# Attention steps of three quads put ahead of whole convs, copies spread over the direct branch, pads cleared later, direct product two chunks ahead of the attended one

## What was changed

For the first three quads the attention steps get later slots, nearly all even, so they stand ahead of a whole conv; "trans" of half 0 stays in slot 5 of its quad, the last quad keeps its slots, and its write of PA ("keep") stands two slots behind the last conv's "den". The first part of a conv now has its ten groups on the high part and the second part the five on the low part (FIRST). VectorE makes the two high copies, then evicts OV, then makes the two low copies. In the direct branch the eight copies of convs 0 and 1 stand one behind each VTb eviction, instead of four ahead of the first and four ahead of the last. The gather of quad q - 2 is issued one conv later. The memsets of the pads stand behind GpSimd's affine operations, and the waits for them move from ScalarE to SyncE and TensorE. The first projection of an image does the products with the high part of two chunks before those with the low part. In the finish the direct product runs two chunks ahead of the attended one, and ScalarE, VectorE and GpSimd take their parts in a matching order.

```diff
+DIRECT_COPIES = {1: (0, 0), 2: (0, 1), 3: (0, 2), 4: (0, 3), 5: (1, 0), 6: (1, 1), 7: (1, 2), 8: (1, 3)}
...
-FIRST = 8
+FIRST = 2 * TAPS
...
             steps = []
-            for q in range(QUADS):
-                steps += {5: [("trans", q, 0)], 6: [("trans", q, 1), ("kv", q, 0)], 7: [("kv", q, 1)], 8: [("sel", q, 0)],
-                          9: [("den", q, 0), ("p", q, 0)], 10: [("den", q, 1)]}.get(s - 2 * TY * q, [])
+            late = {0: (12, 10, 14), 1: (12, 10, 14), 2: (10, 9, 11)}
+            for q in range(QUADS - 1):
+                den0, sel, den1 = late[q]
+                steps += {5: [("trans", q, 0)], 6: [("trans", q, 1)], 8: [("kv", q, 0), ("kv", q, 1)], sel: [("sel", q, 0)],
+                          den0: [("den", q, 0), ("p", q, 0)], den1: [("den", q, 1)]}.get(s - 2 * TY * q, [])
+            q = QUADS - 1
+            steps += {5: [("trans", q, 0)], 6: [("trans", q, 1), ("kv", q, 0)], 7: [("kv", q, 1)], 8: [("sel", q, 0)],
+                      9: [("den", q, 0), ("p", q, 0)], 10: [("den", q, 1)]}.get(s - 2 * TY * q, [])
...
-                      3: [("norm", 0, 1), ("high", 0, 0), ("scale", last, 0)],
+                      3: [("norm", 0, 1), ("high", 0, 0), ("scale", last, 0), ("keep", last, 0)],
...
-                        if ty == 1 and q >= 2:
+                        if ty == 2 and q >= 2:
                             gather(pp, q - 2)
...
-                act.wait_ge(s_pad, (img + 1) * TY * RB * 3)
...
+                    normal_high(pp, 2)
+                    invert(pp, 3)
+                    if last_pair(img, pair):
+                        rstd(img * 2 + 3)
                     for d in range(NC):
...
                         act.activation(QAS[:, 0, d % 2, :], attended(d), ACT.Copy).then_inc(s_fah, 1)
-                        if 2 <= d + 1 < NC:
-                            normal_high(pp, d + 1)
                         if 3 <= d + 2 < NC:
-                            invert(pp, d + 2)
-                        if d == 1 and last_pair(img, pair):
-                            rstd(img * 2 + 3)
+                            normal_high(pp, d + 2)
+                        if 4 <= d + 3 < NC:
+                            invert(pp, d + 3)
...
-            def lower_rows(pp, n):
+            def shifted_rows(pp, n, h, low):
                 m = n % 2
+                to = {32: 0, 64: 96}[low]
                 dve.wait_ge(s_ct[m], (pp * (CONVS // 2) + n // 2 + 1) * 32)
-                for h in range(2):
-                    for to, low in ((0, 32), (96, 64)):
-                        V.tensor_copy(CT[to:to + 32, m, :, h, 0:NB * WP],
-                                      CT[low:low + 32, m, :, h, WP:(NB + 1) * WP]).then_inc(s_cth, 1)
+                V.tensor_copy(CT[to:to + 32, m, :, h, 0:NB * WP],
+                              CT[low:low + 32, m, :, h, WP:(NB + 1) * WP]).then_inc(s_cth, 1)
...
-                lower_rows(pp, 0)
                 for u in range(DU):
-                    if u == DU - 1:
-                        lower_rows(pp, 1)
                     dve.wait_ge(s_dt, pp * DU + u + 1)
                     if u >= 2:
                         dve.wait_ge(s_dkv, pp * DU + u - 1)
                     V.tensor_scalar(VTb[0:TP, u % 2, :, :, 0:32],
                                     PS[0:TP, DBANK[u % 2] + 1, :].rearrange("p (j g m) -> p j g m", j=4, g=4),
                                     MX[0:TP, 1, 1:2], None, ALU.mult).then_inc(s_dv, 1)
+                    if u in DIRECT_COPIES:
+                        n, j = DIRECT_COPIES[u]
+                        shifted_rows(pp, n, j // 2, (32, 64)[j % 2])
                 dve.wait_ge(s_dkv, pp * DU + DU)
...
-                        if what == "p":
+                        if what == "p" and q < QUADS - 1 or what == "keep":
...
                     if s % 2 == 1 and 2 <= n + 1 < CONVS:
-                        lower_rows(pp, n + 1)
+                        for low in (32, 64):
+                            shifted_rows(pp, n + 1, 0, low)
                     if s % 2 == 1 and n < CONVS and n % TY == 1:
                         q = n // TY
                         dve.wait_ge(s_conv, pp * CONVS + n + 3)
                             dve.wait_ge(s_at, pp * 2 * QUADS + 2 * q)
                         V.tensor_scalar(OV[:, :].rearrange("p (a b) -> p a b", a=2), PS[:, 2 * (n % 2):2 * (n % 2) + 2, :],
                                         SCA[:, 0:1], None, ALU.mult).then_inc(s_ev[1], 1)
+                    if s % 2 == 1 and 2 <= n + 1 < CONVS:
+                        for low in (32, 64):
+                            shifted_rows(pp, n + 1, 1, low)
                     if last_pair(img, pair) and s % 2 == 1:
                         e = n - STAT_SLOT
...
+                if last:
+                    variance(img * 2 + 3)
                 normal(pp, 2)
+                normal_low(pp, 2)
+                relu_q(pp, 4)
                 dve.wait_ge(s_fah, pp * NC + 1)
                 V.tensor_tensor(QAS[:, 1, 0, :], attended(0), QAS[:, 0, 0, :].bitcast(F32), ALU.subtract).then_inc(s_fal0, 1)
-                if last:
-                    variance(img * 2 + 3)
-                for c in range(1, NC + 3):
-                    d = c - 1
-                    if 4 <= c + 2 < NC:
-                        relu_q(pp, c + 2)
-                    if 2 <= d < NC:
-                        normal_low(pp, d)
-                    if 3 <= d + 1 < NC:
-                        normal(pp, d + 1)
+                for c in range(2, NC + 3):
+                    if 3 <= c + 1 < NC:
+                        normal(pp, c + 1)
                     if last and c == AHEAD_DVE:
                         chunk0(img + 1, 0)
                     d = c - 3
                             xs = rows(X[:, k, :], HB8 * bh, HB8, t)
                             V.scalar_tensor_tensor(out=xs, in0=PS[:, OBANK[d % 3] + k, :].rearrange("p (b w) -> p b w", w=W),
                                                    scalar=VEC[:, 7, k:k + 1], in1=xs, op0=ALU.mult, op1=ALU.add).then_inc(s_fin, 1)
+                    if c + 3 < NC:
+                        relu_q(pp, c + 3)
+                    if 3 <= c + 1 < NC:
+                        normal_low(pp, c + 1)
                     if last and c == 3:
                         affine_map(img * 2 + 3, 1.0)
...
-                    pe.wait_ge(s_lo1, img * NC + 2 * c + 2)
-                    for n in range(RB):
-                        ty, t, _ = unit(n)
-                        i = 0
-                        for k in range(KT):
-                            for a, b in SPLIT:
-                                last = MM_(PS[:, n, c * width:(c + 1) * width].rearrange("p (c b w) -> p c b w", c=2, w=W), W1[:, a, k, ty, :],
-                                           XN[:, 2 * c:2 * c + 2, b, k, :].rearrange("p c (b t w) -> p c b t w", t=RB, w=W)[:, :, :, t, :],
-                                           start=(i == 0), stop=(i == 3 * KT - 1))
-                                i += 1
-                        if c == NC // 4 - 1:
-                            last.then_inc(s_pj, 1)
+                    for b in range(2):
+                        if b == 0:
+                            pe.wait_ge(s_hi1, img * NC + 2 * c + 2)
+                        else:
+                            pe.wait_ge(s_lo1, img * NC + 2 * c + 2)
+                        for n in range(RB):
+                            ty, t, _ = unit(n)
+                            for k in range(KT):
+                                for a in ((0, 1), (0,))[b]:
+                                    last = MM_(PS[:, n, c * width:(c + 1) * width].rearrange("p (c b w) -> p c b w", c=2, w=W),
+                                               W1[:, a, k, ty, :],
+                                               XN[:, 2 * c:2 * c + 2, b, k, :].rearrange("p c (b t w) -> p c b t w", t=RB, w=W)[:, :, :, t, :],
+                                               start=((a, b, k) == (0, 0, 0)), stop=((b, k) == (1, KT - 1)))
+                            if c == NC // 4 - 1 and b == 1:
...
-                for d in range(NC + 1):
-                    if 3 <= d + 2 < NC:
-                        denominator(pp, d + 2)
-                    if d == 2 and last_pair(img, pair):
-                        pe.wait_ge(s_gvar, img * 2 + 3)
-                    if 2 <= d < NC:
-                        direct(pp, d)
-                    if d >= NC - 1 and last_pair(img, pair):
+                denominator(pp, 3)
+                if last_pair(img, pair):
+                    pe.wait_ge(s_gvar, img * 2 + 3)
+                direct(pp, 2)
+                for e in range(NC):
+                    if e >= NC - 2 and last_pair(img, pair):
                         pe.wait_ge(s_fln, pp * NC + NC - 1)
-                        chunk0(img + 1, d - NC)
-                    e = d - 1
+                        chunk0(img + 1, e + 1 - NC)
                     if e == 0:
                         pe.wait_ge(s_pa, (pp + 1) * QUADS)
```

(54 more changed lines are left out.)

## The program it belongs to

```python
# x: (16, 256, 64, 64); both layers are pre-activation residuals behind a group norm
x = x + layer0(gn(x))              # 4-head linear attention, RMS norms
x = x + layer1(gn(x))              # multi-scale linear attention

def layer1(x):
    qkv = conv1x1(x, w_qkv)                       # 256 -> 768 channels
    dw  = depthwise5x5(qkv, w_dw)                 # 768 channels, padding 2
    agg = grouped1x1(dw, w_pw)                    # 96 groups of 8 channels
    ms  = concat([qkv, agg], axis=1)              # 64 heads of 3*8 channels
    q, k, v = relu(q), relu(k), [v, 1]            # per head, over 4096 positions
    kv  = einsum('bhnd,bhne->bhde', k, v)
    out = einsum('bhnd,bhde->bhne', q, kv)
    out = out[..., :-1] / (out[..., -1:] + 1e-15)
    return batch_norm(conv1x1(out, w_proj))       # 512 -> 256
```

## The kernel as it stood

| | |
|---|---|
| median of 3 runs | 969.22 us (968.63 to 974.6) |
| profiled execution | 969.36 us, span 967.5 us on the slowest core |
| spans of the 8 cores | 953.7 to 967.5 us |
| PE busy | 775.7 us (80%) |
| DVE busy | 693.6 us (72%) |
| ACT busy | 454.7 us (47%) |
| POOL busy | 309.1 us (32%) |
| convs (L1582) | 183.3 us of PE, 5760 matmuls |
| CT copies (L1079) | 160.0 us of DVE, 192 copies |
| CT transfers (L526) | 96, median 4.1 us from issue to landing |

### Its profile

One profiled execution on the slowest core, in us unless ns is written; L12 is line 12 of the kernel. 1 busy time (PEld: TensorE's weight loads), 2 busy tenths in 40 slices (PEclk: granted clock), 3 DMA queues, 4 the chain that ended last, 5 costly groups with the idle time before them and its releaser, 6 DMA issues.

```text
span 967.5 us, 27077 instructions; the slowest of 8 cores (953.7 to 967.5 us)
## 1 busy us (share of the span) xinstructions
PE 775.7 (80%) x11810; PEld 451.9 (47%) x11810; DVE 693.6 (72%) x1076; ACT 454.7 (47%) x702; POOL 309.1 (32%) x331
## 2 busy tenths in 40 slices
PE   0688775988787998878798988498878799887877
PEld 0366333464344646434455743246434464634445
DVE  5899487658668755788887848765766875567676
ACT  0786574534336442222677748353533644322263
POOL 0769687001114200111487508800111420001142
PEclk9999796989999999999998979699999999999999
DMA  8032510216541022875156000021554102146506
GB/s 267 20 122 69 138 69 0 63 35 139 123 107 46 1 63 57 206 195 120 23 160 212 3 1 1 0 52 41 132 135 108 45 1 56 42 109 154 108 22 174
DMA packets 50469, 82.71 MB, mean 85 GB/s; under 512 B 5296, under 2 KB 33712, under 8 KB 49328
## 3 DMA queue, kind: packets, MB, share of 16 engines
q1 hardware_dynamic: 50352, 80.98, 33.4%
HBM read 31.06 MB, written 13.11 MB: 46 GB/s over the span
## 4 chain that ended last, share of the span: by engine, by line
PE 50%; DVE 19%; issue 10%; DMA 9%; SPq 6%; ACT 4%; POOL 3%; DVEq 0%; ACTq 0%; POOLq 0%
PE PS L1500 11%; PE PS L1582 9%; DMA CT<-QKV 6%; DVE CT L1079 5%; PE PS L1617 4%; PE PS L1684 3%; PE PS L1450 3%; PE PS L1434 3%; PE PS L1524 3%; SPq L498 3%; PE PS L1693 2%; PE PS L1421 2%; PE PS L1387 2%; SPq L526 2%; DMA QA<-OQ 2%
## 5 line engine op out<-in xcount | busy, mean ns | idle before, releaser
L1582 PE MATMUL PS<-CT,CW 64*32 64x512 f16 x5760 | 183.3, 386 | 23.9 <-DVE CT L1079 19.9
L1079 DVE COPY CT<-CT 32x2176 f16<-32x2176 f16 x192 | 160.0, 833 | 22.3 <-DMA CT<-QKV 17.0
L672 POOL TENSOR_TENSOR OQ<-OQ,DN 128x512 f32<-128x512 f32 x24 | 31.0, 1290 | 453.9 <-ACT DN L871 453.9
L1582 PEld LDWEIGHTS PS<-CT,CW 64*32 64x32 f16 x5760 | 80.2, 93 | 101.2 <-issue 50.8
L1500 PE MATMUL PS<-XN,W 128*128 128x512 f16 x528 | 115.3, 379 | 1.9 <-DVE QKV L1089 0.9
L1089 DVE SCALAR_TENSOR_TENSOR QKV<-PS,QKV 128x512 f16<-128x512 f32 x96 | 65.3, 690 | 49.1 <-ACT QKV L838 49.1
L838 ACT ACTIVATE QKV<-PS 128x512 f16<-128x512 f32 x96 | 56.9, 598 | 71.8 <-PE PS L1500 66.8
L1500 PEld LDWEIGHTS PS<-XN,W 128*128 128x128 f16 x528 | 51.2, 98 | 65.2 <-DVE QKV L1089 1.9
L1617 PE MATMUL PS<-QS_SPLIT,PA 128*128 128x512 f32 x192 | 52.0, 410 | 10.6 <-DVE QS_SPLIT L1187 10.6
L1434 PE MATMUL PS<-QS_SPLIT,PD 128*128 128x512 f32 x192 | 55.9, 427 | 4.3 <-DVE QS_SPLIT L1061 4.3
L564 POOL TENSOR_TENSOR CT<-QKV 128x512 f32<-128x512 f16 x32 | 38.7, 1225 | 54.0 <-DVE QS_SPLIT L1061 34.6
(11 more groups left out here) (175 smaller groups left out, 1523.2 us busy)
## 6 DMA issues: line engine op xcount, KB each, us to landing
CT<-QKV SPq DMA_DIRECT2D x96, 289.0 KB, 4.1
XN<-in_x SPq DMA_DIRECT2D x16, 512.0 KB, 6.3
X<-in_x SPq DMA_DIRECT2D x4, 2048.0 KB, 10.0
QA<-OQ SPq DMA_DIRECT2D x64, 128.0 KB, 4.2
out_y<-X SPq DMA_DIRECT2D x16, 512.0 KB, 4.0
CW<-wc_split SPq DMA_DIRECT2D x48, 160.0 KB, 4.1
WPA<-in_wpa SPq DMA_DIRECT2D x16, 128.0 KB, 4.3
wc_split<-CW SPq DMA_DIRECT2D x24, 80.0 KB, 1.8
```

Source lines behind the costliest of these rows:

```text
L1079: V.tensor_copy(CT[to:to + 32, m, :, h, 0:NB * WP], CT[low:low + 32, m, :, h, WP:(NB + 1) * WP]).then_inc(s_cth, 1)
L1582: last = MM_(PS[32 * g:32 * g + 32, 2 * m + R, :].rearrange("p (b w) -> p b w", w=W), CW[64 * R:64 * R + 64, n % CWR, g % 2, a, dx, :], mv ...
```

## A guess before measuring

In the conv stage TensorE waits for CT, 6.3 us from issue through two copies. Terms of 30 us (convs), 14 us (direct branch), 5 us (finish) and perhaps 1 us per image sum to 51, shaded to 48: 921 us, range 905 to 944.

## Timing with the edit

The kernel now needs 2.8% less time.

The changed kernel takes 943.11 us (median of 4 runs, 940.92 to 949.27) against 970.48 us for the kernel before in the same comparison: a ratio of 0.972, 95% interval 0.966 to 0.978. That is 27 us less, where 48 us less was forecast. Now and then the cores of one die run at a lower granted clock and the execution takes some per cent longer; all ratios here are of executions without that.

A forecast was written before the change was run, and what follows sets the result against it.

The forecast's parts named there:

- The direct branch: Direct branch: a copy after each VTb removes four 2.8 us waits, and perhaps 1 us of lower clock after it: 14 us.
- The conv stages: Conv stages: waits for CT copies and OV shrink, taking 7.5 of some 14 idle us per stage, four stages: 30 us.
- idle time removed is time gained: Conv stages: 7.5 of some 14 idle us per stage were taken as gain, 30 us over four stages.
- The headline of the change: Conv stages: two to three us of steps per gap beside whole convs should cover the 6.3 us beyond the first quad.
- The forecast's way to a slower kernel: Later gather holds SyncE's queue before each next CT transfer, postponed steps pile up: about 985 us; slower by over 1%: 0.03.
- The finish: Finish: the direct product of chunk 2, about 1.5 us, fills part of a 2.8 us wait four times: 5 us.
- The first projection: First projection of each image: with the high part first it may start 1 us earlier per image.
- the pads: Pad memsets: said to lie off the path, with no gain counted.

## Looking back

### Why the prediction was right on the direct branch and wrong on the convs

The change was forecast to take 48 us off, in a range of 905 to 944 us, and took 27 us off, 943.11 us: just inside the range, at its slow end. That it lies inside at all is luck: the bound is 0.9 us away, and one of the four runs, 949.27 us, lies outside. The main cause of the gain is the order of VectorE's work: the copies of CT no longer stand ahead of evictions that TensorE waits for. The kernel before with only the two copy reorderings has a ratio of 0.968, the whole change one of 0.967 on the same chip. In the profiled executions the direct branches fall from 63.6 to 47.7 us and the conv stages from 331.4 to 319.1 us.

**The direct branch was right.** The forecast took 14 us from it: four waits of 2.8 us for VTb behind four copies, and about 1 us each of lower clock behind them. The four branches lost 16.0 us, with the spread copies alone as in the whole change. The clock was worth more than forecast: most direct branches had a granted clock of 0.89 before and all have 1.00 now, and on core 7, where the first one rose from 0.80, its busy time fell from 13.74 to 11.20 us. The spread copies alone gave a ratio of only 0.993 (0.990 to 0.997), 3 to 10 us, so not all of the 16.0 us shows in the time.

**The conv stages failed by their size, and the step that failed is that idle time removed is time gained.** The forecast took 30 us: the waits for OV and for the copies, covered by steps put ahead of whole convs (OV is the value tile that TensorE transposes, CT the rows that a conv reads, brought by a DMA and copied by VectorE). All waits but those for instructions did fall, from 44.6 to 13.5 us, the 30 us that the forecast had counted. But the stages became only 12.3 us shorter. 14.9 us came back as waits of TensorE for its own instructions (11.9 to 26.8 us), and 4.0 us as busy time, with a mean granted clock of 0.967 instead of 0.989. The instructions come in packets of 16,384 bytes, some 127 matmuls each, and a packet that meets a CT transfer starts 2.6 us after TensorE enters the stretch ahead instead of 1.2 us. Before, packets were nearly as late beside such a transfer (2.4 us), but the delay mostly fell into a wait for OV or for a copy. With those waits gone it ends on TensorE. Two runs show the stops for what they are: with 80 matmuls added at the start they moved by exactly 80 matmuls in the program, and with half of the transfer's bytes the instruction waits fell from 26.8 to 12.5 us, the granted clock in the stages was 1.00, and the kernel took 916.8 us.

**The headline of the change gained nothing.** The forecast saw the attention steps put ahead of whole convs as what covers the transfer. They did take 11 to 14 us off the waits for engines and DMAs, and lost more. With the old slots put back the conv stages took 312.5 and 314.0 us, with the later ones 319.1, 318.1 and 316.2 us. The gain of the stages stands elsewhere: OV evicted between the high and the low copies, with ten groups of the conv on the high part first, brought them from 334.0 to 319.0 us, and the gather issued one conv later from 319.0 to 311.7 us.

**The forecast's way to a slower kernel came true in part, and cost little.** It feared that the later gather would hold SyncE's queue ahead of the next CT transfer in every quad. Moved alone, that gather did the reverse: it was the old place that held two transfers of each pair, by 0.8 and 0.6 us, and the conv stages became 7.3 us shorter. Together with the later slots it does hold one transfer of each pair, by 1.2 us, because two convs then end only 5.4 us apart, and SyncE's issues between them take over 6 us. The later slots thus take back most of what the later gather gave: the delays of a core sum to 9.2 us before, 7.0 us in the changed kernel and 2.5 us in the changed kernel with the old slots. The postponed steps did not pile up at the end, as the kernel is faster by 27 us.

**The finish was wrong.** The direct product of chunk 2, put into the wait for the gathered values, was to gain 5 us. The wait ahead of the attended product did fall, from 10.6 to 1.9 us. But the product and the waits ahead of the direct products fill that time and more: the first attended product starts 15.15 us behind the first denominator instead of 14.5 us, and in the second finish 16.7 us instead of 15.1 us (medians of the cores). And the moved product had stood between the first two attended ones, where it covered VectorE's adds into X. The changed kernel, core 7, the first attended products and the direct product behind them:
```profile
294.76 1.64 PE L1629 MATMUL PS<-QS_SPLIT,PA 128*128 128x512 f32 x6 [0.45 <-DVE QS_SPLIT L1202]
...
296.70 1.96 PE L1629 MATMUL PS<-QS_SPLIT,PA 128*128 128x512 f32 x6
...
300.97 1.64 PE L1446 MATMUL PS<-QS_SPLIT,PD 128*128 128x512 f32 x6 [1.45 <-DVE X L1215]
```
The direct product of chunk 3 now waits for a PSUM bank until VectorE has added chunk 0: 8.2 us of such waits over the span, and 6.4 us for ScalarE's part. From the first attended product to the next projection core 7 needs 24.79 us, against 23.73 us before, both at a granted clock of 1.00. Five of the eight cores before had a clock of 0.93 there and needed 25.2 us, so over the cores the two parts leave each finish 0.3 us longer, 39.9 us against 39.6 us. The four finishes, with layer 0 of the second image, became 3.3 us longer in all, 2.3 us of it in the stretch from the second finish to the next image. In the first finish all kernels here with the new order have the 39.9 us and all with the old one the 39.6 us; none has the new order alone.

**The first projection gained nothing, as little as the pads were off the path.** The forecast gave the order with the high part first 1 us per image. The projection starts 1.45 us earlier and the direct branch starts when it did, 41.6 us behind the statistics product in both kernels: the later chunks wait for VectorE (waits of the projection on QKV of VectorE, 3.6 us on the slowest core against 0.9 us). The pads were called off the path, and they were on it. The kernel before, core 7, with its memsets still running beside VectorE:
```profile
147.69 1.77 DVE L1013 COPY G<-MV 128x2 f32<-128x2 f32 x1
147.74 0.15 POOL L650 MEMSET QKV<- 128x68 f16 x1
```
The last memset of the pads ends at 149.43 us. The changed kernel, core 7, with GpSimd idle:
```profile
146.94 0.17 DVE L1021 COPY G<-MV 128x2 f32<-128x2 f32 x1
```
A copy of two elements per partition, on the only chain that leads into layer 1, is 1.6 us shorter. The stretch up to the statistics product went from 149.9 to 148.6 us. The same copy of the second image shrank as well, inside the stretch from the second finish to the next image, which became 2.3 us longer all the same. In all kernels here with the memsets in their old place both copies take 1.77 us on every core, in all with the later memsets 0.17 us.

### What to carry to other kernels

Before idle time of TensorE is counted as gain, ask what else was hidden in it: in a long unrolled program that is the fetch of its own instructions, and the count of matmuls and weight loads per microsecond beside the DMA load of the stage is where to look first. Look for stops inside a run of matmuls that have no wait in the program, at the same matmul on every core. And try the parts of a change one by one: here two reorderings of one engine's work carried the gain, the part that gave the change its name cost time, and a line that moved a DMA by one conv was worth 7 us with the old slots. Parts can also take from each other: with the later slots the same line holds a transfer again.

### What the runs showed of the hardware

- TensorE's instructions arrive in packets of 16,384 bytes, 256 instructions, and are delayed by data transfers beside them. In the conv stages a packet took 0.9 us, at most 1.9 us, and in the stop shown above TensorE resumed 1.3 us behind its end. Halving the bytes of the data transfer beside them halved these waits, from 26.8 to 12.5 us.
- A long stop is often followed by a lower granted clock. Behind the stop of 2.20 us that ended at 229.71 us on core 7 the clock was 0.50, the 1.2 GHz level, from 231.34 us on for 3.4 us, and conv matmuls took 606 to 631 ns instead of 373 to 386 ns. Of the five stops of over 1.85 us in the conv stages of core 7 four were followed by such a fall. With the same matmuls and fewer stops the busy time of the conv stages fell, from 278.9 us in the changed kernel to 267.7 us with half of the transfer, where no core had a fall in them.

```profile
231.34:234.75 3.41, 3.41 (x66) 1.43 (x73) 3.15 (x7) 0.00 (x0) 0.00 (x0) 0.50 0.76 149
```

- DMA issues take time on SyncE's queue, and the next one stands behind them: the four issues of a gather took 3.66 to 4.59 us, and the transfer behind them was issued up to 1.2 us late (mean of the cores).
- A VectorE copy of two elements that started just as GpSimd's memsets ran took 1.77 us instead of 0.17 us. The Trainium skill, "SBUF — State Buffer", section "SBUF: two separate sides", says that VectorE in some modes and GpSimd take one shared pair of ports as an exclusive lock, for a whole instruction, and that the loser is blocked. The trace agrees in that the copy ends only when the last memset does, at 149.4 us, and is short with the memsets elsewhere; it was held through a row of 16 memsets and not through one. No run varied the mode of the copy.
- 40 small float32 products of 32 columns stand as 80 matmuls in the trace and took 17.12 us in a row, 214 ns each, at a granted clock of 1.00.
